# Layer 1's filters of a pair in alternating row groups, and 24 chunks of sender rows fetched row by row

## The chip, the core and the metric

The kernel runs on one core of one Trainium2 chip, in one launch. The metric is the device time of that launch in microseconds (us); smaller is better. The engines are PE (TensorE, matmuls), DVE (VectorE), ACT (ScalarE), POOL (GpSimd) and SP (SyncE, which only issues transfers). "PEld" in the profile is TensorE's weight load, "SPq", "ACTq" and "DVEq" are work of an engine's own sequencer, such as a DMA issue or a register load.

## The reference

Two layers of message passing over the same graph, 6,250 nodes of 128 channels and 100,000 edges whose receivers `dst` are sorted. Each layer's output is added to its input and normalised over the channels.

```python
# layer 0
h = x @ W_lin.T
basis = gaussian_smearing(edge_weight)                 # 50 values for an edge
ef = shifted_softplus(basis @ Wf1 + bf1) @ Wf2 + bf2   # the edge's filter
agg = segment_sum(h[src] * ef, dst)
x = layernorm(x + shifted_softplus(agg @ Wm1 + bm1) @ Wm2 + bm2)
# layer 1: s = 32 scalar channels, v = 32 vectors of 3
emb = radial_embedding(edge_weight)                    # 8 values for an edge
g = silu(silu(emb @ mlp_w0 + mlp_b0) @ mlp_w1 + mlp_b1)
w = (g @ mlp_w2 + mlp_b2).reshape(-1, 4, 32)           # the edge's four filters
ss, vv = (s @ W_up0)[src], (v @ W_up1)[src]            # scaled
Y = direction of the edge, times sqrt(3)
messages = w0*ss, w1*ss*Y, w2*vv, w3*(vv . Y)          # 256 values for an edge
x = layernorm(x + (segment_sum(messages, dst) @ W_out) / 16)
```

## The kernel before

**Edges.** The edges are padded to 100,352. A chunk is 128 edges, one for each partition; a half is four chunks (512 edges), a pair two halves. There are 784 chunks, 196 halves and 98 pairs, in order of the receiver, so that a half's receivers lie within a window of 128 nodes. Where they don't, another branch does the work; with these inputs it doesn't run.

**The rows of the senders.** Before each layer a table with a row of 128 float32 (512 bytes) for each node is in HBM: `h_dram` for layer 0, `v_dram` for layer 1. POOL's `gather` (L472) goes through the halves and issues one indirect DMA for each chunk (L481), which takes the 128 indices from `senders` and brings 128 rows into `sent[:, n % 4, j, :]`. There are four slots of a half each; before half n POOL waits until the message of half n - 4 is done (`msg`).

**Layer 0, for each half.** SP's `move_basis` (L546) loads the lengths of a pair of halves, four DMAs (L558, L561), and stores two pieces of the finished basis for layer 1 (L568). It waits (L113) until TensorE has read the buffer two pairs before. ScalarE makes the basis (L681, L684). TensorE multiplies it (`hidden0`, L890: eight instructions for the two halves of a pair, in alternating row groups, as the halves lie in partitions 0 to 49 and 64 to 113). VectorE and ScalarE apply the softplus, TensorE makes the filter (L838 and the bias, L840), VectorE the message (`msg0`, L1231), TensorE sums the messages over a window (`window_sums`, L853), VectorE adds the window to `sums` (L1205).

**Layer 1, for each pair.** SP loads the embedding (`load_embedding`, L583). TensorE's `hidden1` (L909) and `second1` (L917) make the two hidden layers for both halves at once, each product in a bank of its own, with ScalarE's silu behind each (L740, L747). The halves lie in partitions 0 to 63 and 64 to 127 of `h2`. For each half TensorE's `filter1` (L920) makes the filters, VectorE's `msg1` the messages (L1242 to L1266), TensorE sums them, two products of four chunks (L853). A float32 matmul appears as two instructions in the trace. `filter1` waits for the second silu of its pair and for the message of the half that held its bank:

```python
rows = slice(p * HIDDEN, (p + 1) * HIDDEN)          # p is the half's parity
products(filtB[p], HALF_CHUNKS, P, lambda j: h2[rows, g, j * P:(j + 1) * P],
         w2_sb[rows, :], 2).then_inc(L1["filt"], 1)
```

**Order.** Each engine's program is written out step by step. At step h of layer 1 TensorE does `hidden1(h)` where h is even and `second1(h - 1)` where it is odd, then `filter1(h - 3)`, then `window_sums(h - 5)`; VectorE does the window of h - 6 and the message of h - 4; ScalarE the first silu of a pair at even steps and the second at odd ones. When the receivers of a unit of 512 nodes are complete, its dense work is put between the steps (`early_at`); in layer 1 that is `output_unit` on TensorE (banks 6 and 7 in turn), `statistics` and `done_unit` on VectorE and `root` on ScalarE, which loads two tables of functions.

Of the kernel before, what the change touches and what calls it, by code (L numbers as in the profile page):

```python
# [30 lines left out]
P = 128  # L31
# [30 lines left out]
class Counter:  # L62
# [3 lines left out]
    def __init__(self, eng=None, it=0):  # L66
        self.eng, self.it, self.known = eng, it, {}
# [55 lines left out]
def for_halves(eng, iterations, step, behind, alone=()):  # L123
# [3 lines left out]
    for n, here in enumerate(written):  # L127
# [3 lines left out]
        if end > here + 1:  # L131
            with eng.Fori(here + 1, end) as it:
                counter = Counter(eng, it)
                for s in range(SLOTS):
                    step(Half(s, count, counter))
# [58 lines left out]

def complete_after(edges, nodes, halves):
# [6 lines left out]
def build(nc, x, src, dst, edge_attr, edge_weight, W_lin, Wf1, bf1, Wf2, bf2, Wm1, bm1, Wm2, bm2,  # L202
# [18 lines left out]
    all_windows = width // WINDOW  # L221
    assert chans == P and pairs <= P and all_windows % 2 == 0
# [23 lines left out]
    ones_bf = sb("ones_bf", [3, P], BF16)  # L246
# [19 lines left out]
    bias3 = sb("bias3", [3, 3, P], BF16)  # L266
# [18 lines left out]
    sent = sb("sent", [P, SLOTS, HALF_CHUNKS, P])  # L285
    basis = sb("basis", [P, 2, HALF])
# [37 lines left out]
    filtB = quads[2:4]  # L324
    winps = bank[4:6]
# [12 lines left out]
    d_x, d_bases, d_up = sems("d_x", len(units)), sem("d_bases"), sem("d_up")  # L338
# [42 lines left out]

    every = [{k: sems(f"every{n}_{k}", 2) for k in ("onehot", "window", "added")} for n in range(2)]
# [5 lines left out]
    def ways_at(h):  # L388

        return h.rel - 8 if h.counter.eng is None and 8 <= h.rel < 8 + 14 else None  # L390

# [31 lines left out]
    def _(pool):  # L423
# [48 lines left out]
        def gather(sm, table):  # L472
# [14 lines left out]
        gather(L0, h_dram)  # L487

        pool.wait_ge(s_table, 16 * len(units))
        gather(L1, v_dram)  # L490
# [3 lines left out]
    def _(sp):  # L494
        sp.dma_start(W_lin_sb[:], W_lin).then_inc(d_wlin, 16)

        def load_features(u):
# [3 lines left out]
                         rows.rearrange("(t p) c -> p t c", p=u.rows)).then_inc(d_x[u.rel], 16)  # L501
# [25 lines left out]

        def load_layer1_weights():
            sp.wait_ge(s_blocks, 1)
            for s in range(2):  # L530
# [15 lines left out]
        def move_basis(h):  # L546
# [25 lines left out]
            if h.rel == 6:  # L572
                load_layer1_weights()
        sp.wait_ge(s_const, 8)
# [34 lines left out]
    def _(act):  # L609
# [85 lines left out]

        def layer0(h):

            if h.parity == 0 and h.real():
# [18 lines left out]
            if u is not None:  # L717
                root(dense0, u)
        act.wait_ge(s_weights, 1)
        all_halves(iterations, layer0, 4)  # L720
# [14 lines left out]
        def layer1(h):  # L735
            if h.parity == 0 and h.real():
# [4 lines left out]
            if h.parity == 1:  # L741
                b = h.before(1)
                if b.real():
# [3 lines left out]
                    a.activation(h2[:, g, :], bank[1][:], ACT.Silu, bias=b1_c)\  # L747
                        .then_inc(L1["act2"], 1)
            u = early_at(h.rel - 8)
            if u is not None:  # L750
# [3 lines left out]
                a.preload_act_table_set("silu_and_others")  # L754
        all_halves(iterations, layer1, 1)
# [8 lines left out]
    def _(pe):  # L764
# [23 lines left out]
        def turn_unit(sm, u):  # L788
            pe.wait_ge(d_x[u.rel], 16)
# [44 lines left out]
        def products(out_bank, n_tiles, rows, lhs, weight, which):  # L834


            for j in range(n_tiles):
                t_.matmul(out_bank[0:rows, j, :], lhs(j), weight, start=(j == 0), stop=False,  # L838
                          skip_group_check=True)
            return t_.matmul(out_bank[0:rows, 0:n_tiles, :], ones_bf[:, 0:rows],  # L840
                             bias3[:, which:which + 1, :].broadcast_to([3, n_tiles, P]),
# [62 lines left out]
        def hidden1(h):  # L904
# [3 lines left out]
            wait(pe, L1["act1"], b.pair_upto())  # L908
# [3 lines left out]
        def second1(h):  # L912
            g = h.pair_slot
            wait(pe, L1["act1"], h.pair_upto())
            b = h.before(2)
            wait(pe, L1["act2"], b.pair_upto())
            t_.matmul(bank[1][:, :], w1_sb[:], h1[:, g, :], start=True, stop=True)\  # L917
                .then_inc(L1["filt2"], 1)

        def filter1(h):  # L920
            p, g = h.parity, h.pair_slot
            b = h.before(2)
            wait(pe, L1["msg"], b.upto())
            wait(pe, L1["act2"], h.pair_upto())
            rows = slice(p * HIDDEN, (p + 1) * HIDDEN)
            products(filtB[p], HALF_CHUNKS, P, lambda j: h2[rows, g, j * P:(j + 1) * P],
                     w2_sb[rows, :], 2).then_inc(L1["filt"], 1)
# [28 lines left out]
        def up_unit(sm, u, out_quads):  # L956

            wait(pe, sm["copied"], u.upto())
            pe.wait_ge(d_up, 16 * 18)
# [73 lines left out]
        def layer1(h):  # L1033
# [6 lines left out]
            if b.real():  # L1040
# [601 lines left out]
```

## Time and profile before

| | |
|---|---|
| time, median of 3 runs | 2052.5 us (2051.0 to 2055.72) |
| the profiled execution's own time | 2056.81 us |
| its span, first to last instruction | 2055.0 us |
| mean granted clock of TensorE | 0.860 of full speed |
| busy share of the span | PE 88%, PEld 66%, DVE 69%, ACT 31%, POOL 73% |
| first and last gather of layer 0 start at | 40.2 and 1017.9 us |
| first and last gather of layer 1 start at | 1045.6 and 2034.0 us |

The profile is one execution. Its span leaves out what lies around the program, 1.81 us here. A busy share is an average over stages: layer 0 is the first half of the span, layer 1 the second. Matmuls are pipelined, so PE's busy time is not PE at its peak. A row with "SPq" or "ACTq" is the time that an engine's sequencer took to issue a transfer, not the transfer's own time.

### The profile page before, as it was taken

How to read it: one execution, taken by the hardware profiler on the slowest of the kernel's cores; microseconds unless marked ns; L12 is line 12 of the kernel's file. 1: busy time of each engine (PE TensorE's matmuls, PEld its weight loads, DVE VectorE, ACT ScalarE, POOL GpSimd, SP SyncE). 2: the span in 40 equal slices, each digit the busy share in tenths (PEclk: the TensorE clock that was granted, in tenths of full speed). 3: DMA queues.
4: the chain of work that ended last, by engine and by line, in shares of the span. 5: the costliest groups of instructions: out<-in, count | busy, mean ns of one | idle time of the engine just before them, and what ended most of it. 6: DMA issues, size and time to landing. Idle time of an engine off the chain costs nothing.

```text
span 2055.0 us, 30184 instructions
## 1 busy us (share of the span) xinstructions
PE 1813.6 (88%) x10130; PEld 1359.9 (66%) x10130; DVE 1410.7 (69%) x3184; ACT 635.9 (31%) x951; POOL 1497.0 (73%) x1610
## 2 busy tenths in 40 slices
PE   5877778778887888888789999999999999999997
PEld 4655666556665566666547777777777777777775
DVE  4785555656566666666556876777676777787876
ACT  4544443444444444444331111111111111121221
POOL 5777777777777777777647777777777777777774
PEclk8888788888889788788868998998888899899998
DMA  7322222222222222222311222222222212122231
GB/s 200 104 80 79 81 85 79 80 79 80 80 83 82 75 84 80 80 80 80 104 48 54 56 57 57 57 57 56 56 57 57 55 53 55 55 57 58 57 108 46
DMA packets 99487, 150.69 MB, mean 73 GB/s; under 512 B 33916, under 2 KB 59174, under 8 KB 99230
## 3 DMA queue, kind: packets, MB, share of 16 engines
q0 software_dynamic: 50656, 103.11, 18.7%
q1 hardware_dynamic: 48336, 43.56, 7.0%
q10 hardware_dynamic: 336, 2.01, 0.3%
q8 instruction: 87, 1.43, 0.3%
q14 instruction: 72, 0.59, 0.1%
HBM read 135.33 MB, written 13.21 MB: 72 GB/s over the span
## 4 chain that ended last, share of the span: by engine, by line
PE 47%; POOL 35%; issue 13%; DVE 3%; DMA 2%; SPq 0%; ACT 0%; DVEq 0%; ACTq 0%
POOL sent L481 35%; PE bank L853 21%; PE bank L838 11%; PE bank L917 5%; PE bank L909 5%; PE bank L840 3%; PE bank L1023 1%; PE bank L937 1%; DMA sent<-up_table,senders 1%; PE bank L890 0%; DMA x_sb<-in_x 0%; DMA radial_embedding<-basis 0%; DMA basis<-near_lengths 0%; PE bank L800 0%; DVE onehot L1192 0%
## 5 line engine op out<-in xcount | busy, mean ns | idle before, releaser
L481 POOL DMA_INDIRECT sent<-up_table,senders x784 | 739.7, 944 | 276.4 <-issue 228.9
L481 POOL DMA_INDIRECT sent<-h_table,senders x784 | 739.9, 944 | 259.9 <-issue 237.5
L853 PE MATMUL bank<-onehot,msg 128*128 128x128 f32 x4704 | 745.6, 318 | 8.7 <-DVE msg L1266 4.7
L853 PEld LDWEIGHTS bank<-onehot,msg 128*128 128x128 f32 x4704 | 662.3, 222 | 120.1 <-issue 107.9
L838 PE MATMUL bank<-Wf_sb,hid 128*128 128x128 f32 x1568 | 262.3, 320 | 173.3 <-DVE msg L1231 171.2
L838 PEld LDWEIGHTS bank<-Wf_sb,hid 128*128 128x128 f32 x1568 | 229.7, 225 | 199.4 <-DVE msg L1231 196.3
L1231 DVE TENSOR_TENSOR msg<-bank,sent 128x512 f32<-128x512 f32 x196 | 135.4, 691 | 306.4 <-issue 271.5
L838 PEld LDWEIGHTS bank<-w_sb,h 64*128 64x128 f32 x1568 | 192.5, 190 | 168.6 <-issue 155.1
L1205 DVE TENSOR_TENSOR sums<-sums,bank 128x128 f32 (+1 forms) x392 | 136.9, 349 | 221.6 <-PE bank L853 218.7
L1192 DVE TENSOR_TENSOR onehot<-relT,bank 128x512 f32<-128x512 f32 x392 | 265.9, 678 | 8.4 <-PE bank L853 8.1
L691 ACT ACTIVATE soft<-soft 128x512 f32<-128x512 f32 x196 | 122.9, 627 | 440.6 <-DVE soft L1212 440.6
L838 PE MATMUL bank<-w_sb,h 64*128 64x128 f32 x1568 | 230.5, 288 | 4.3 <-DVE msg L1266 4.3
L747 ACT ACTIVATE h<-bank,cols 128x512 f32<-128x512 f32 x98 | 67.3, 687 | 439.3 <-PE bank L917 439.3
L740 ACT ACTIVATE h<-bank,cols 128x512 f32<-128x512 f32 x98 | 67.3, 687 | 366.4 <-PE bank L909 366.4
L840 PE MATMUL bank<-bias,ones_bf 3*128 3x512 bf16 x405 | 167.8, 414 | 0.0
L1212 DVE TENSOR_SCALAR soft<-bank,cols 128x512 f32<-128x512 f32 x196 | 145.2, 741 | 16.5 <-PE bank L890 11.3
L890 PE MATMUL bank<-basis,Wf_sb 50*128 50x256 f32 x784 | 143.2, 496 | 13.0 <-ACT basis L684 13.0
L1221 DVE SCALAR_TENSOR_TENSOR hid<-bank,cols,soft 128x512 f32<-128x512 f32 x196 | 145.9, 745 | 8.5 <-ACT soft L693 8.5
L693 ACT ACTIVATE soft<-soft,half_const 128x512 f32<-128x512 f32 x196 | 141.4, 721 | 6.4
L1247 DVE TENSOR_TENSOR dots<-sent,bank 128x384 f32<-128x384 f32 x196 | 108.5, 554 | 34.1 <-DMA sent<-up_table,senders 28.3
L890 PEld LDWEIGHTS bank<-basis,Wf_sb 50*128 50x128 f32 x784 | 83.9, 230 | 63.6 <-issue 40.8
L917 PE MATMUL bank<-h,w_sb 128*128 128x512 f32 x196 | 124.4, 723 | 1.6 <-ACT h L740 1.6
(140 smaller groups left out, 1416.4 us busy)
## 6 DMA issues: line engine op xcount, KB each, us to landing
basis<-in_edge_weight SPq DMA_DIRECT2D x196, 100.0 KB
sent<-h_table,senders POOLq DMA_INDIRECT x784
sent<-up_table,senders POOLq DMA_INDIRECT x784, 2.5
basis<-near_lengths SPq DMA_DIRECT2D x196, 16.0 KB
radial_embedding<-basis SPq DMA_DIRECT2D x196, 16.0 KB
emb_in<-radial_embedding SPq DMA_DIRECT2D x98, 32.0 KB
x_sb<-in_x SPq DMA_DIRECT2D x12, 256.0 KB, 7.2
h_table<-h SPq DMA_DIRECT2D x12, 256.0 KB, 3.7
```

What stands on the lines that cost most here:

```text
L481: pool.indirect_dma_start(sent[:, n % SLOTS, j, :], None, table, bass.IndirectOffsetOnAxis(pick, 0))\
L693: a.activation(tile_, tile_, ACT.Ln, scale=0.5, bias=half_const[:, :])\
L838: t_.matmul(out_bank[0:rows, j, :], lhs(j), weight, start=(j == 0), stop=False, skip_group_check=True)
L840: return t_.matmul(out_bank[0:rows, 0:n_tiles, :], ones_bf[:, 0:rows], bias3[:, which:which + 1, :].broadcast_to([3, n_tiles, P]), start=F ...
L853: last = t_.matmul(ps[:, k, :], msg[:, p, j, k * P:(k + 1) * P], onehot[:, p, j, :], start=(j == 0), stop=(j == HALF_CHUNKS - 1))
L890: last = t_.matmul(filtA[q.slot][:, cs], Wf1_sb[rows, :], basis[rows, q.pair_slot, cs], start=True, stop=True, skip_group_check=True)
L917: t_.matmul(bank[1][:, :], w1_sb[:], h1[:, g, :], start=True, stop=True)\
L1192: v.tensor_tensor(onehot[:, p], by_chunk(relT, h).rearrange("p (j a) -> p j a", a=1) .broadcast_to([P, HALF_CHUNKS, WINDOW]), numbers[p].r ...
L1205: v.tensor_tensor(here, here, ps[:, 0:outputs, :], ALU.add).then_inc(sm["added"], 1)
L1212: v.tensor_scalar(soft[:, p, :], filtA[h.slot][:, :], bf1_c, EXP_CAP, ALU.add, ALU.min)\
L1221: v.scalar_tensor_tensor(out=hid[:, p, :], in0=filtA[h.slot][:, :], scalar=bf1_s, in1=soft[:, p, :], op0=ALU.add, op1=ALU.max)\
L1231: v.tensor_tensor(msg[:, p, :, 0:P], filtB[0], sent[:, h.slot], ALU.mult)\
```

## The change

**Rows.** 24 chunks are no longer gathered by POOL: eight of layer 0 and eight of layer 1 (chunk 3 of a half, every 22 halves, from half 40) by SP, and eight of layer 1 (chunk 2, every 20 halves, from half 38) by ScalarE. `fetch_rows` loads up to seven indices into registers and issues one DMA of one row of 512 bytes for each, into a buffer `by_rows` (two for each engine). SP does 12 rows at a time, behind each pair's basis or embedding loads; ScalarE six or seven at the end of each step of layer 1. Two steps after its half ScalarE copies a complete buffer into `sent` (`place_rows`); VectorE's message waits for that copy and for 48 or 32 counts of POOL's gathers in place of 64.

**Filters.** `filter1` does a pair at once, its matmuls in turn from partitions 0 to 63 and 64 to 127, with four banks for the filters in place of two; the bias has a second copy at partitions 64 to 66, which three more small DMAs load. Both hidden products of a pair share bank 0, so `hidden1` waits for the second silu of the pair before. The outputs of a unit have bank 7 (the last unit bank 0) and wait for the unit before.

**Small things.** The loads of the features signal two units at a time; POOL clears a part of `unit_in` behind `sums`, and ScalarE and VectorE wait for that.

```diff
+    row_halves = [Rows(0, "sp", 3, 16, 22, 12, halves),   # layer, engine, chunk, start,
+                  Rows(1, "sp", 3, 16, 22, 12, halves),   # halves apart, rows at a time
+                  Rows(1, "act", 2, 16, 20, 13, halves)]
+    by_rows = {e: sb(f"by_rows_{e}", [P, 2, P]) for e in sorted({r.engine for r in row_halves})}
+    filt1 = [quads[i] for i in (1, 2, 3, 6)]
+    def output_bank(u):
+        return quads[0 if u is units[-1] else 7]
+    def fetch_rows(eng, engine_type, r, table, some, k):
+        if len(some) == 0:
+            return
+        if some[0] == 0:
+            wait(eng, s_placed[r], k - 1)
+        pair, column = r.place(k)
+        for first in range(some[0], some[-1] + 1, 7):
+            now = range(first, min(first + 7, some[-1] + 1))
+            _, numbers_now = nc.values_load_multi_w_load_instructions(
+                src_i[pair:pair + 1, column + now[0]:column + now[-1] + 1], ...)
+            for i, number in zip(now, numbers_now):
+                eng.dma_start(by_rows[r.engine][i:i + 1, k % 2, :], table[bass.ds(number, 1), :])\
+                    .then_inc(d_by_rows[r][k % 2], 16)
...
+        g.memset(unit_in[:, 0:2], 0.0).then_inc(s_cleared, 1)        # POOL
...
                 for j in range(HALF_CHUNKS):                         # POOL, gather
+                    if j in chunks_by_rows(layer, n):
+                        continue
...
-                         rows.rearrange("(t p) c -> p t c", p=u.rows)).then_inc(d_x[u.rel], 16)
+                         rows.rearrange("(t p) c -> p t c", p=u.rows)).then_inc(d_x[u.rel // 2], 16)
...
+            for part in range(3):                                    # SP, load_layer1_weights
+                sp.dma_start(bias3[HIDDEN + part:HIDDEN + part + 1, 2, :],
+                             bparts[:, part, 2 * P:3 * P]).then_inc(d_up, 16)
...
+            if h.real():                                             # SP, move_basis
+                own_rows(0, h.rel, h_dram)
...
             load_embedding(Half(n, halves))                          # SP, layer 1
+            if n % 2 == 0:
+                own_rows(1, n, v_dram)
...
+        def place_rows(layer, sm, n):                                # ScalarE
+            for r in rows_of_layer(layer):
+                k = r.number(n)
+                if k is None:
+                    continue
+                wait(act, d_by_rows[r][k % 2], (k // 2 + 1) * P * 16)
+                wait(act, sm["msg"], n - SLOTS + 1)
+                a.activation(sent[:, n % SLOTS, r.chunk, :], by_rows[r.engine][:, k % 2, :],
+                             ACT.Copy).then_inc(s_placed[r], 1)
...
         def layer1(h):                                               # ScalarE
+            place_rows(1, L1, h.rel - 2)
...
-                    a.activation(h2[:, g, :], bank[1][:], ACT.Silu, bias=b1_c)\
+                    a.activation(h2[:, g, :], bank[0][:], ACT.Silu, bias=b1_c)\
...
+            own_rows(1, h, v_dram)
...
-            wait(pe, L1["act1"], b.pair_upto())                      # TensorE, hidden1
+            wait(pe, L1["act2"], b.pair_upto())
...
+            for j in range(HALF_CHUNKS):                             # TensorE, filter1
+                for q in (h, o):
+                    rows = slice(q.parity * HIDDEN, (q.parity + 1) * HIDDEN)
+                    t_.matmul(filt1[q.slot][:, j, :], h2[rows, g, j * P:(j + 1) * P],
+                              w2_sb[rows, :], start=(j == 0), stop=False, skip_group_check=True)
+            for q in (h, o):
+                three = slice(q.parity * HIDDEN, q.parity * HIDDEN + 3)
+                t_.matmul(filt1[q.slot], ones_bf[three, :],
+                          bias3[three, 2:3, :].broadcast_to([3, HALF_CHUNKS, P]),
+                          start=False, stop=True, skip_group_check=True).then_inc(L1["filt"], 1)
...
-            if b.real():                                             # TensorE, step of layer 1
+            if b.parity == 0 and b.real():
                 filter1(b)
...
-                wait(pe, s_done, u.upto(2))
-                output_unit(dense1, u, quads[6 + u.slot])
+                wait(pe, s_done, u.upto(1))
+                output_unit(dense1, u, output_bank(u))
...
-            wait(dve, L1["landed"][h.slot], h.uses(64))              # VectorE, msg1; msg0 alike
+            rows_there(1, L1, h)
```

## Rows read from the trace of the kernel before

**Rows 1.** The page's part 4: shares of the chain that ended last, by engine.

```profile
PE 47%; POOL 35%; issue 13%; DVE 3%; DMA 2%; SPq 0%; ACT 0%; DVEq 0%; ACTq 0%
```

**Rows 2.** Busy time by stretch, with granted clock, DMA share and GB/s.

```profile
400.00:600.00 200.00, 160.77 (x899) 121.63 (x898) 125.61 (x234) 85.81 (x128) 151.23 (x161) 0.84 0.28 81
1400.00:1600.00 200.00, 200.00 (x1059) 150.82 (x1058) 141.47 (x365) 31.82 (x46) 151.23 (x161) 0.84 0.21 57
```

**Rows 3.** The gather's line 481: count, min/median/max ns, first and last start.

```profile
L481 POOL DMA_INDIRECT sent<-h_table,senders x784: 940/944/1039, 40.2 to 1017.9; - x196
L481 POOL DMA_INDIRECT sent<-up_table,senders x784: 938/944/961, 1045.6 to 2034.0; - x196
```

**Rows 4.** What POOL waited for over the whole run: us, times, longest.

```profile
POOL sent L481 <- DVE relT L1111: 21.2, 1, 21.2
POOL sent L481 <- DVE msg L1266: 20.7, 32, 2.4
```

**Rows 5.** Timeline of TensorE, layer 1, a fast pair: start us, us.

```profile
1301.99 1.02 PE L917 MATMUL bank<-h,w_sb 128*128 128x512 f32 x2
1302.94 1.16 PE L838 MATMUL bank<-w_sb,h 64*128 64x128 f32 x8
1304.03 0.38 PE L840 MATMUL bank<-bias,ones_bf 3*128 3x512 bf16 x1
1304.34 2.05 PE L853 MATMUL bank<-onehot,msg 128*128 128x128 f32 x16
...
1310.67 1.02 PE L917 MATMUL bank<-h,w_sb 128*128 128x512 f32 x2
```

**Rows 6.** Timeline of TensorE, layer 1, a slow pair.

```profile
1484.66 1.16 PE L838 MATMUL bank<-w_sb,h 64*128 64x128 f32 x8
...
1494.99 1.16 PE L838 MATMUL bank<-w_sb,h 64*128 64x128 f32 x8
```

**Rows 7.** Timeline in layer 0: the first product's matmuls, in alternating row groups.

```profile
505.10 0.73 PEld L890 LDWEIGHTS bank<-basis,Wf_sb 50*128 50x128 f32 x8 [0.23 <-issue]
505.10 1.14 PE L890 MATMUL bank<-basis,Wf_sb 50*128 50x256 f32 x8
```

**Rows 8.** Timeline of SP's own DMA issues, at the start and in layer 0.

```profile
2.87 14.10 SPq L500 DMA_DIRECT2D x_sb<-in_x  x11
...
39.19 1.88 SPq L523 DMA_DIRECT2D bias<-bparts  x3
41.19 0.44 SPq L558 DMA_DIRECT2D basis<-in_edge_weight  x1
...
499.79 0.29 SPq L558 DMA_DIRECT2D basis<-in_edge_weight  x1
500.12 0.30 SPq L561 DMA_DIRECT2D basis<-near_lengths  x1
```

**Rows 9.** Register loads and address arithmetic on VectorE's sequencer, by line.

```profile
L1274 DVEq TENSOR_LOAD <-bases x100: 520/964/2279, 52.5 to 2039.4; - x100
...
L1599 DVEq TENSOR_LOAD <-sorted_flag x1: 333/333/333, 1045.4 to 1045.4; - x1
...
L1205 DVEq FUSED_REGOPS  x392: 46/46/46, 68.3 to 2044.0; - x196
```

**Rows 10.** Timeline of ScalarE: an activation and the DMA issue behind it.

```profile
45.99 0.81 ACT L684 ACTIVATE basis<-basis,exp_bias,exp_scale 122x512 f32<-122x512 f32 x1
46.00 0.32 ACTq L704 DMA_DIRECT2D sums<-in_edge_attr  x1
```

**Rows 11.** SP's own waits in layer 0: us in total, times, longest.

```profile
SPq L113 <- PE bank L890: 632.4, 93, 11.7
```

**Rows 12.** Groups by line: a memset on POOL.

```profile
L442 POOL MEMSET basis<- 128x1024 f32 x1 | 1.0, 951 | 0.1
```

**Rows 13.** Timeline after SP's load of layer 1's weights.

```profile
74.59 0.72 ACT L681 ACTIVATE basis<-basis,neg_centers 122x512 f32<-122x512 f32 x1 [6.85 <-DMA basis<-near_lengths]
...
75.33 0.94 POOL L481 DMA_INDIRECT sent<-h_table,senders  x1 [0.30 <-DVE msg L1231]
```

More of the change, by code:

```diff
@@ L192, in each_unit, with __init__, number, iterations @@
     for_units(eng, nodes, own, 0)
+class Rows:
+    def __init__(self, layer, engine, chunk, start, apart, rows, halves):
+        self.layer, self.engine, self.chunk = layer, engine, chunk
+        self.start, self.apart, self.rows = start, apart, rows
+        self.first = start + apart + 2
+        self.count = (halves - 2 - self.first) // apart + 1
+        assert apart % 2 == 0 and apart // 2 * rows >= P
+    def number(self, n):
+        k, rest = divmod(n - self.first, self.apart)
+        return k if rest == 0 and 0 <= k < self.count else None
+    def iterations(self):
+        return [(self.first + k * self.apart) // SLOTS for k in range(self.count)]
+    def place(self, k):
+        n = self.first + k * self.apart
+        return n // 2, n % 2 * HALF + self.chunk * P
+    def of_pair(self, n):
+        k, rest = divmod(n - self.start, self.apart)
+        if not 0 <= k < self.count:
+            return None, range(0)
+        return k, range(min(rest // 2 * self.rows, P), min((rest // 2 + 1) * self.rows, P))
 def complete_after(edges, nodes, halves):
@@ L470, in table_stored, with gather @@
                 pool.wait_ge(sm["stored"][s], stores_of(s))
-        def gather(sm, table):
+        def gather(sm, table, layer):
             for n in range(halves):
@@ L486, in _ @@
         table_stored(table0)
-        gather(L0, h_dram)
+        gather(L0, h_dram, 0)
         pool.wait_ge(s_table, 16 * len(units))
-        gather(L1, v_dram)
+        gather(L1, v_dram, 1)
     @block.sync
@@ L1223, in soft0, with rows_there @@
                 .then_inc(L0["soft"], 1)
+        def rows_there(layer, sm, h):
+            last = h.counter.start * SLOTS + h.rel
+            fewer = sum(len(chunks_by_rows(layer, n)) for n in range(h.slot, last + 1, SLOTS))
+            wait(dve, sm["landed"][h.slot],
+                 h.counter.value(64, (h.rel // SLOTS + 1) * 64 - 16 * fewer))
+            for r in rows_of_layer(layer):
+                if h.counter.eng is None and r.number(h.rel) is not None:
+                    wait(dve, s_placed[r], r.number(h.rel) + 1)
         def msg0(h):
@@ L1227, in msg0 @@
             wait(dve, L0["filt"], h.upto())
-            wait(dve, L0["landed"][h.slot], h.uses(64))
+            rows_there(0, L0, h)
             b = h.before(2)
@@ L1592, in _ @@
                 dve.sem_inc(every[0]["added"][q], 1)
-            for_halves(dve, iterations, layer0_any, 0, range(2, 6))
+            for_halves(dve, iterations, layer0_any, 0,
+                       itertools.chain(range(2, 6), *(r.iterations() for r in rows_of_layer(0))))
             units_any()
```

91 lines of the change are left out of this document (63 added, 28 removed).

## The prediction, made before the changed kernel ran

> **What bounds the kernel now.** I read four views, from the coarse to the fine. The chain of waits gives TensorE the largest share and POOL the second, 47% and 35% [rows 1]; that alone would make TensorE the thing to relieve. The windows say otherwise. In both layers POOL is busy for the same 151.23 of 200 us, with the same 161 instructions, while TensorE goes from 161 us in layer 0 to all 200 in layer 1 [rows 2]: POOL's pace does not change when TensorE's load does. The reader should see in the gather's line that each of the 784 gathers of a layer takes 0.944 us on POOL, and that the first and the last of layer 0 start 977.7 us apart: 1.249 us each, 0.944 of work and 0.30 between two [rows 3]. In layer 1 the same count takes 988.4 us, 1.262 each, 10.7 us more. POOL's waits there say where those come from: 32 waits for the vector engine's messages, 20.7 us in all with the ordinary 0.30 in each [rows 4]. So POOL's issue of gathers is the bound of both layers, and in layer 1 something holds it back by about 10.7 us.
>
> That something is TensorE. In a fast stretch a pair of halves takes it 8.68 us [rows 5], in a slow one 10.33 [rows 6], with a mean granted clock of 0.84 over that window [rows 2], that is, time at 1.2 GHz between stretches at 2.4. POOL's pace for a pair (8 gathers) is 9.99 us. TensorE loses ground in slow pairs and regains it in fast ones, and only where it falls four halves behind does POOL wait.
>
> **Part 1, the gathers that go.** Layer 0 loses 8 gathers, layer 1 loses 16. At 1.249 us each that is 10.0 and 20.0 us, as long as POOL stays the bound. DMA engines are busy 0.28 and 0.21 of these windows [rows 2], so I see no bound in the transfers themselves.
>
> **Part 2, the filters in alternating row groups.** In the fast pair eight instructions of a filter and its bias take 1.40 us (1302.94 to 1304.34), 2.80 for the pair [rows 5]. The trace has one place where matmuls alternate between row groups, the first product of layer 0: eight of 256 columns in 1.14 us, 0.143 each, against 0.475 for 512 columns, or 0.238 for 256, in the product that does not alternate [rows 5, 7]; a ratio of 0.60. Its weight loads take 0.73 us for eight [rows 7], so 16 take at least 1.46. I take that, with the two biases overlapped at 0.35: 1.81 us, 1.0 saved in a pair. The bounds are no gain, if weight loads do not overlap, and 1.1, the ratio on the whole. TensorE's mean pair of 10.09 us (988.4 over 98) becomes 9.1, under POOL's new 9.79 (768 gathers over 98 pairs); 0.3 would do. POOL's 10.7 us of waiting then go too.
>
> The Trainium skill (TensorE: Matmul & The Clock Gate, Part 3) models two such tiles as one matmul and some 4 ns, a ratio of 0.5, which would save 1.4 us a pair. The trace's 0.60 is short of that; POOL would be the bound by either.
>
> **Part 3, the rows that come.** Each of the 24 chunks now costs 128 DMA issues, with a register load for at most seven indices and an address computed for each. No row shows such an issue, so I bound it. SP's plain issues follow each other at 0.33 us [rows 8]; three copies within one partition, the nearest in shape, took 1.88 us, 0.63 each [rows 8]. They came first after a pause, and the basis load behind them still took 0.44 in place of 0.29 [rows 8], so part of it may be a cold start. Address arithmetic is 0.05, a register load 0.33 alone and 0.96 in the median where the vector engine runs ahead of it [rows 9]. A row costs 0.38 to 0.68; being between the two, I take the middle, 0.53, and 0.52 for a load, the least that the load of several values took [rows 9].
>
> On SP in layer 0 one chunk is spread over eleven pairs. These hold 66 issues of its own (21.8 us), 128 rows (67.8) and 21 loads (10.9): 100.5 us. POOL needs 87 gathers for them, 108.7 us. So SP fits with 8 us left; with rows at 0.68 it needs 119.7 and does not, and the crossing is at 0.59 a row. Behind the rows on SP stand the next pair's basis loads, for which ScalarE waits, then TensorE; what covers them today is SP's 632 us of waiting, 6.8 for each of 93 pairs [rows 11]. In layer 1 SP has one load a pair and fits at any of these prices (87.0 + 10.9 + 3.6 = 101.5 of 107 us).
>
> The Trainium skill (DMA: Bandwidth & Descriptors, Latency and other measured facts) puts a register load at about 0.6 us at least. The trace has one of 0.33, so that floor does not hold here; with 0.6 SP's sum would be 102.2.
>
> On ScalarE in layer 1 a chunk is spread over ten pairs: 128 rows and 20 loads, 78.2 us, against 78.1 gathers, 97.5 us. It fits; at 0.68 a row and 0.96 a load it needs 106.2 and does not. A DMA issue starts 0.01 us after the activation in front of it starts [rows 10], so issues run beside the activations, but a later activation queues behind them. The second activation of a pair comes six rows and a load after the first: 3.7 us, 5.3 with both activations at 0.8 [rows 10]. One bank now holds both products, so the next pair's first product waits for it; TensorE has a second product, the filters and two windows before that, 0.95 + 1.81 + 4.1 = 6.9 us [rows 5]. Covered, by 1.6 us.
>
> **Part 4, the small edits.** ScalarE's copies into place wait for rows whose last fetch is four or five halves old, and for the message of the half that held the slot; behind them stand the basis or the first activation. They come 24 times, two halves ahead of use: nothing. The new memset is like the basis memset, 0.95 us [rows 12], in the 21.2 us in which POOL waits before its first gather [rows 4]; uncovered it would cost those 0.95. Features waited for two units at a time: the first product starts one load later, but the table's stores stand behind all 13 loads on SP, so nothing; if they were not the later ones, one load's 1.28 us (14.10 for eleven) [rows 8]. The outputs' single bank: units finish at least eight halves apart, and one needs three. Three bias copies join the weight loads of layer 1 on SP, 1.9 us [rows 8]; just behind them ScalarE waits 6.85 us for a basis load, and POOL's next gather starts as a message frees its slot [rows 13]. There is no cover there: +1.9.
>
> **The sum.** -10.0 - 20.0 - 10.7 + 1.9 = -38.8 us. The profiled execution took 2056.8 us, so 2018.0; the median of the runs shown is 4.3 lower, so 2014.
>
> **The rivals.** *SP becomes layer 0's bound* (slower). The place is the basis loads; the price is the row. At 0.68 each block of eleven pairs takes 119.7 us where it took 109.9, eight times: +78, less 30.7 from layer 1: 2100. The nearest row in shape speaks for it, the basis loads' 0.29 and 0.30 [rows 8] against. Between 0.59 and 0.63 SP is the bound and the kernel is still faster; from 0.63 it is slower. *ScalarE becomes layer 1's bound* (slower). At 106.2 against 100.9 us before, eight times: +42, less 1 from the pairs without rows and 8.1 from layer 0: 2085. For it: a register load may have to wait for what runs before it, as the vector engine's median shows. *TensorE isn't relieved*: the row groups overlap nothing, layer 1 keeps its 988.4 us, and only layer 0 gains: 2044. Against it stand the 0.60 of layer 0's first product. *Both SP and ScalarE fall behind*: 2052.5 + 78 + 41 = 2172.
>
> **Chances and range.** The forecast 0.58; SP 0.18, a third of it below 0.63 a row; ScalarE 0.10; TensorE 0.09; both 0.05. About 0.2% is what a measurement of this kernel can tell from no change, 4 us here. Faster: 0.58 + 0.06 + 0.09 less a little near zero, 0.70; same 0.04; slower 0.26. The forecast's own range is 2007 (no cost at the weight loads, and the best of the runs) to 2030 (half of the waits left, some stalls). Down to 0.2 left out, the range takes in TensorE's case, SP's up to break-even and the lower part of the slower ones: 2006 to 2070.
>
> **What would show it.** Right: POOL's gathers are 776 and 768, still some 1.249 us apart in both layers, with almost no wait for messages; SP's row issues, with arithmetic, are under 0.59 us apart, and SP still waits for the first product in layer 0; a pair's filters take 1.8 us of TensorE, which now waits for messages in layer 1. Wrong: SP never waits in layer 0 and POOL waits for layer 0's messages; or ScalarE's second activation comes late and TensorE's first product of a pair waits for it; or the filters still take 2.8 us. The number falls first with the price of a row.

## The result, and the profile after

The changed kernel took 2021.9 us in the median of four runs (2018.0 to 2025.5), the kernel before 2054.1 beside it (2051.0 to 2056.9): a ratio of 0.986, 95% interval 0.984 to 0.988. Forecast were 2014 and a range of 2006 to 2070. The profiled execution took 2020.94 us, its span 2018.9, 36.1 less than the span before.

The chain of waits, for [rows 1]:

```profile
POOL 67%; issue 23%; PE 5%; DVE 3%; DMA 2%; ACT 1%; SPq 0%; DVEq 0%; ACTq 0%
```

Busy time of the engines in the two stretches of [rows 2], with the same columns:

```profile
400.00:600.00 200.00, 158.69 (x899) 120.36 (x898) 127.56 (x237) 87.14 (x132) 151.09 (x161) 0.84 0.29 83
1400.00:1600.00 200.00, 171.55 (x1157) 124.40 (x1155) 150.10 (x394) 35.10 (x53) 150.99 (x160) 0.93 0.21 59
```

TensorE has gone from the head of the chain to 5%. In layer 1 it is busy 172 of 200 us where it was busy all of them, and POOL's 151 have not moved. The gather's line, for [rows 3]:

```profile
L554 POOL DMA_INDIRECT sent<-h_table,senders x776: 938/944/1296, 37.8 to 1008.1; - x194
L554 POOL DMA_INDIRECT sent<-up_table,senders x768: 940/944/961, 1038.2 to 1995.9; - x192
```

What POOL waited for over the whole run, for [rows 4]:

```profile
POOL sent L554 <- DMA up_table<-sums: 29.1, 1, 29.1
POOL sent L554 <- DMA h_table<-h: 18.4, 1, 18.4
POOL sent L554 <- DVE msg L1373: 3.6, 5, 2.3
POOL sent L554 <- DVE msg L1408: 2.1, 7, 0.3
```

Layer 1 went from 988.4 to 957.7 us between its first and last gather, and none of its seven waits for a message is above the ordinary 0.3. Layer 0's gathers began 2.4 us earlier (37.8 for 40.2), and POOL lost that again at some 65 us. Two timelines of POOL, before and after:

```profile
64.09 0.94 POOL L481 DMA_INDIRECT sent<-h_table,senders  x1 [0.30 <-issue]
65.34 0.94 POOL L481 DMA_INDIRECT sent<-h_table,senders  x1 [0.30 <-issue]
```

```profile
62.16 0.94 POOL L554 DMA_INDIRECT sent<-h_table,senders  x1 [0.30 <-issue]
65.45 0.94 POOL L554 DMA_INDIRECT sent<-h_table,senders  x1 [2.35 <-DVE msg L1373]
```

Before, POOL came to 65.3 us without a pause; now it stands there for the message of an early half. From there to the end the 36.1 us are: layer 0 from 65 us to its last gather -9.8 (942.7 for 952.5), from there to layer 1's first gather +2.3 (30.0 for 27.7), layer 1 -30.7, behind the last gather +2.0 (23.0 for 21.0), and 0.1 at the start.

### The profile page after: what moved, and what is told of

Same layout as the page of the kernel before. It is cut to its first block, busy times and chain, and to the rows that moved or that the text cites. A ratio compares the mean times of both kernels' runs of the same rounds, so it can differ in the third digit from the quotient of the medians.

```text
span 2018.9 us, 39761 instructions
## 1 busy us (share of the span) xinstructions
PE 1646.4 (82%) x10130; PEld 1225.8 (61%) x10130; DVE 1406.5 (70%) x3184; ACT 642.7 (32%) x975; POOL 1475.4 (73%) x1587
## 4 chain that ended last, share of the span: by engine, by line
POOL 67%; issue 23%; PE 5%; DVE 3%; DMA 2%; ACT 1%; SPq 0%; DVEq 0%; ACTq 0%
POOL sent L554 67%; PE bank L964 1%; DMA sent<-up_table,senders 1%; PE bank L979 1%; DMA x_sb<-in_x 0%; PE bank L1069 0%; PE bank L1016 0%; DMA radial_embedding<-basis 0%; PE bank L1041 0%; PE bank L1035 0%; PE bank L966 0%; DMA sent<-h_table,senders 0%; DVE msg L1373 0%; PE bank L926 0%; DMA basis<-near_lengths 0%
## 5 line engine op out<-in xcount | busy, mean ns | idle before, releaser
L554 POOL DMA_INDIRECT sent<-up_table,senders x768 | 724.7, 944 | 263.1 <-issue 231.9
L979 PE MATMUL bank<-onehot,msg 128*128 128x128 f32 x4704 | 717.6, 309 | 115.3 <-DVE msg L1408 107.1
L979 PEld LDWEIGHTS bank<-onehot,msg 128*128 128x128 f32 x4704 | 639.3, 216 | 283.2 <-DVE msg L1408 180.3
L1053 PEld LDWEIGHTS bank<-w_sb,h 64*128 64x128 f32 x1568 | 98.6, 193 | 83.6 <-issue 63.0
L1041 PE MATMUL bank<-h,w_sb 128*128 128x512 f32 x196 | 115.9, 677 | 14.7 <-ACT h L865 14.5
L1035 PE MATMUL bank<-emb_in,w_sb 16*128 16x512 f32 x196 | 112.8, 656 | 12.2 <-ACT h L872 10.0
L1053 PE MATMUL bank<-w_sb,h 64*128 64x128 f32 x1568 | 117.6, 291 | 0.0
```

The costliest lines, as they stand in the source:

```text
L554: pool.indirect_dma_start(sent[:, n % SLOTS, j, :], None, table, bass.IndirectOffsetOnAxis(pick, 0))\
L979: last = t_.matmul(ps[:, k, :], msg[:, p, j, k * P:(k + 1) * P], onehot[:, p, j, :], start=(j == 0), stop=(j == HALF_CHUNKS - 1))
L1053: t_.matmul(filt1[q.slot][:, j, :], h2[rows, g, j * P:(j + 1) * P], w2_sb[rows, :], start=(j == 0), stop=False, skip_group_check=True)
```

## The experiments

Each run's ratio is to the kernel before beside it, whose median lay between 2048.7 and 2053.2 us; runs that did not stand side by side are compared by their ratios.

**The small edits alone, and the kernel before once more.** The first is the changed kernel without rows and with the filters, banks and waits of before.

```
-    row_halves = [Rows(0, "sp", 3, 16, 22, 12, halves), ...]
+    row_halves = []
...
-    filter1, hidden1, second1, output_bank of the changed kernel
+    those of the kernel before
```

> The small edits alone: the run with the rows alone, less its rows. Filters, banks and waits of layer 1 are those of the kernel before; what is left of the change is the three bias copies, the added memset, features awaited two units at a time and the order of two waits. The filters alone had come to within 2 us of the kernel before where 9 were expected. Theory: the small edits cost the difference, some 5 us (their profile showed 2.5 more between the layers, 1.5 more behind the last gather): 2058 (1.0025). Rival: they cost nothing, 2053 (1.000), and the filters alone simply have less to give, since POOL's 10.7 us of waiting in the profiled execution of the kernel before, 4 above its median, is more than it waits in most executions.

> The kernel before once more, for a second profile of it. Theory of the rival just named: where this execution is nearer the median of 2053, POOL's waits for messages in layer 1 sum to less than the 20.7 us (10.7 beyond the ordinary 0.30 each) of the first profile, by about as much as the time is shorter, and the stretches between the layers and behind the last gather are 27 to 30 and 21 to 24 us as in the changed kernels, that is, their spread is the executions' own. Theory of the small edits: these two stretches are 27.8 and 21.0 again, within 0.3.

The small edits alone: 2052.9 us, ratio 1.0014 (1.0005 to 1.0023): 1 to 5 us slower, some 3, between the two theories. The kernel before, profiled a second time, took 2047.3, as short as the shortest of its other executions beside it (2047.3 to 2053.3). The gather's line of layer 1, of the small edits alone and then of this execution, and POOL's waits in the latter from 1040 us on:

```profile
L552 POOL DMA_INDIRECT sent<-up_table,senders x784: 938/944/961, 1048.7 to 2030.9; - x196
L481 POOL DMA_INDIRECT sent<-up_table,senders x784: 938/944/957, 1047.9 to 2025.4; - x196
```

```profile
POOL sent L481 <- DMA up_table<-sums: 29.3, 1, 29.3
POOL sent L481 <- DVE msg L1266: 6.4, 21, 0.3
```

977.5 us for 784 gathers, 1.248 each: here POOL was not held back at all. With the small edits alone, whose TensorE does the same work in layer 1, it is 982.2, 4.7 more. So the waiting is 10.7, 4.7 or nothing in three profiles, the most in the longest execution; the 10.7 us of [rows 4] belonged to the one that was profiled first. The 2.3 us between the layers are the executions' own spread too (1047.9 less 1017.7 is 30.2 here, as in the changed kernel). The stretch behind the last gather is 20.1 us here, which neither theory had.

**The filters alone**: the changed kernel with `row_halves = []`.

> The changed kernel without its row fetches: all 784 gathers of each layer go back to POOL; the alternating filters and the small edits stay. My theory: POOL's issue of a gather (1.249 us) bounds both layers, so relieving TensorE takes off only the 10.7 us that POOL waited in layer 1, less 1.9 for the bias copies: 9 us off the kernel before's median, 2045 of 2054 (ratio 0.996), the gathers of both layers 1.249 us apart. Rival, TensorE bounds layer 1 as its share of the chain suggests: 1.4 us saved in each of 98 pairs come off the end, 137 us, near 1917 (0.933). Second rival, the alternation relieves nothing: 2056 (1.001).

2051.2 us, ratio 0.9992 (0.9982 to 1.0001).

```profile
L552 POOL DMA_INDIRECT sent<-h_table,senders x784: 940/945/1308, 38.5 to 1019.5; - x196
L552 POOL DMA_INDIRECT sent<-up_table,senders x784: 940/945/962, 1049.7 to 2028.2; - x196
```

Layer 1 takes 978.5 us, POOL's own pace, and what the second profile of the kernel before has without the filters. TensorE as the bound (1917) is out. Of the 9 us expected, 1.6 came, and even that is at the edge of what can be told from nothing. Against the small edits alone it is about 4.5, good to some 3 us either way. That is what the waiting in most executions is worth by this estimate, and the 4.7 of the profile above is near it; 10.7 is not.

**The rows alone**: filters, banks and waits of before, rows as in the changed kernel.

> The rows alone: row fetches and small edits as in the changed kernel, but layer 1's filters, their banks and the two waits around them as in the kernel before. My theory: layer 0 keeps its 10 us; layer 1 has 768 gathers but stays at TensorE's pace of 10.1 us a pair, 988 us; with the bias copies' 1.9 the sum is 8 off, 2046 (0.996). Rival, TensorE's 10.7 us were only stalls between its clock's levels and POOL's pace is what counts: layer 1 comes to 958 or a few more, 2022 to 2030 (0.985 to 0.988).

2034.5 us in the median, but from 2023.7 to 2047.9; ratio 0.989 (0.987 to 0.991). Neither number holds. The profiled run is the slowest of them: layer 1 takes 979.2 us for 768 gathers. A window of it:

```profile
1500.00:1700.00 200.00, 200.00 (x1074) 150.91 (x1074) 144.12 (x372) 33.12 (x51) 146.57 (x156) 0.85 0.22 57
```

TensorE is busy throughout and POOL issues 156 gathers where it could issue 160. So with rows TensorE is layer 1's bound if it isn't relieved, but its pace isn't the 10.09 us a pair that I took: that number held POOL's own pace. It is 9.99 in this execution (979.2 over 98 pairs); the others are not profiled, and by their times it is down to POOL's own 9.79 in the shortest, an estimate. The longest execution has the lowest mean clock (0.859) and the shortest the highest (0.880).

**Without alternation.** A pair's filters at once, but eight matmuls of one half and then eight of the other.

```
-            for j in range(HALF_CHUNKS):
-                for q in (h, o):
+            for q in (h, o):
+                for j in range(HALF_CHUNKS):
```

> The changed kernel, but the 16 filter matmuls of a pair are issued as eight of one half and then eight of the other, so that neighbours share their row group. Everything else is kept: the filters of a pair at one time, their banks, the rows. My theory: the alternation is what relieves TensorE; without it the filters cost 2.8 us a pair again instead of 1.4, TensorE is back at some 10.1 us a pair and holds POOL to 988 us or a little more in layer 1 instead of 958: 30 us more than the changed kernel, near 2052 (0.999). Rival, the gain came from computing a pair's filters at once, or the rows alone give it: no change from the changed kernel, 2022 (0.985).

2022.9 us, 0.985 (0.983 to 0.987): the time of the changed kernel. My theory falls. The filters in TensorE's timeline, and a window of this kernel:

```profile
1507.20 1.71 PE L1053 MATMUL bank<-w_sb,h 64*128 64x128 f32 x16
1508.84 0.39 PE L1057 MATMUL bank<-bias,ones_bf 3*128 3x512 bf16 x2
```

```profile
1500.00:1700.00 200.00, 180.18 (x1158) 134.80 (x1158) 151.99 (x404) 37.48 (x56) 151.10 (x161) 0.95 0.23 59
```

The same of the changed kernel:

```profile
1498.69 1.16 PE L1053 MATMUL bank<-w_sb,h 64*128 64x128 f32 x16
1499.79 0.39 PE L1057 MATMUL bank<-bias,ones_bf 3*128 3x512 bf16 x2
1500.11 2.05 PE L979 MATMUL bank<-onehot,msg 128*128 128x128 f32 x16
```

```profile
1500.00:1700.00 200.00, 170.37 (x1163) 124.34 (x1162) 151.85 (x404) 37.48 (x56) 150.99 (x161) 0.95 0.21 59
```

Sixteen matmuls in a row take 1.64 us from start to start even without alternation, 2.03 with the biases; with it 1.10 and 1.42; before, two groups of eight with their biases took 2.80 [rows 5]. The alternation gives 0.6 us more, which TensorE only waits away.

The starts of the single matmuls in the traces say why a pair gains without alternation. In the changed kernel they come two by two, 7 ns between the two and about 0.11 us to the next two (0.21 behind the first). In this run they form two equal series of eight in the same steps, which I read as the two halves, and the second series begins 0.554 us after the first, when the last three of the first (at 0.660, 0.772 and 0.883) have not started. So the two row groups overlap for about half of their time here too: this run makes the overlap smaller without taking it away. The next run takes it away.

**Each half on its own, with the new banks.**

```
-            if b.parity == 0 and b.real():
+            if b.real():
                 filter1(b)       # eight matmuls of half b into filt1[b.slot], then its bias
```

> The changed kernel, with its four filter banks and its single bank for both hidden products, but each half's eight filter matmuls issued on their own, two windows apart, as in the kernel before. It parts the two things that remain of the filter change after the order was found not to matter. Theory, what counts is that sixteen matmuls follow each other (1.64 us in the run with the halves in turn, twice 1.09 in the run with the rows alone): TensorE is again at 2.8 us of filters a pair and the time is that of the rows alone, 2030 to 2036 (0.990). Rival, what counts is the four banks in place of two, which let TensorE run two halves further ahead of the vector engine: the time of the changed kernel, 2022 (0.985).

2041.8 us (2028.4 to 2054.2), 0.9955 (0.993 to 0.998), and neither number holds. The chain of the profiled execution, which is one of the two longest:

```profile
PE 48%; POOL 33%; issue 12%; DVE 2%; ACTq 1%; DMA 1%; ACT 1%; SPq 1%; DVEq 0%
```

TensorE is at its head again. From the changed kernel this run differs only in that each half's matmuls are issued on their own, so it is their following each other that relieves TensorE, and the banks of the change without it do not. It is slower than the rows alone, and that I have not taken apart: besides the four filter banks it has the single bank for both hidden products and the outputs' single bank, with their waits.

**Smaller loads on SP.** At most four indices to a load in layer 0, three loads for twelve rows in place of two.

```
-        for first in range(some[0], some[-1] + 1, 7):
-            now = range(first, min(first + 7, some[-1] + 1))
+        most = 4 if (r.engine, r.layer) == ("sp", 0) else 7
+        for first in range(some[0], some[-1] + 1, most):
+            now = range(first, min(first + most, some[-1] + 1))
```

> The changed kernel, but SP in layer 0 loads at most four indices at a time instead of seven: three loads for a pair's twelve rows in place of two. This prices a register load on SP, where SP's own waits for the first product have gone from 632 to 20 us, so that next to nothing covers it. Theory: a load costs 1.4 to 1.6 us with the gap behind it, as the trace of the changed kernel has it (1.28 in the median), a pair on SP takes 11.8 us in place of 10.3, and SP becomes layer 0's bound: about 11 more loads in each of eight blocks of eleven pairs, 16 us a block, of which a few are covered: 100 to 130 us slower than the changed kernel, 2120 to 2150. Rival, the forecast's 0.52 a load: 5.7 us a block, 2025 to 2065. The filter and layer 1 are untouched by it.

2023.5 us: no change. Both theories are wrong about the load. SP's register loads in layer 0 (ns min/median/max) and SP's waits there, in the changed kernel:

```profile
L454 SPq TENSOR_LOAD <-src_i x175: 447/1328/1536, 101.4 to 958.0; - x175
```

```profile
SPq L658 <- ACT basis L778: 15.4, 7, 6.5
SPq L114 <- PE bank L1016: 7.6, 5, 6.0
```

The same in this kernel:

```profile
L455 SPq TENSOR_LOAD <-src_i x255: 459/565/802, 101.0 to 953.7; - x128
```

```profile
SPq L114 <- PE bank L1017: 54.8, 28, 8.3
SPq L659 <- ACT basis L779: 41.3, 24, 8.3
```

More loads cost less in all: a load of four takes 0.57 us, one of seven 1.23 and one of five 1.37 in the median, and SP now waits 96 us in place of 23.

**SP overloaded**: `Rows(0, "sp", 3, 16, 18, 15, halves)`.

> The changed kernel with SP's rows in layer 0 packed closer: a chunk over nine pairs, fifteen rows a pair, loaded as 7, 7 and 1; one more chunk in all (nine). It tests the slower rival of the forecast, that layer 0 follows SP where SP's sum passes POOL's. By the changed kernel's trace nine pairs cost SP 17.9 us for its own issues, 51.2 for 128 rows at 0.40 and some 32 for the loads (1.33 for seven and 0.45 for one, 0.2 behind each): 101 us, and POOL's 71 gathers 88.7. Theory: SP is the bound, each block 12 us longer, nine blocks: 80 to 110 us above the changed kernel, 2100 to 2130. Rival, the fetches are not what layer 0 waits for even then: 2021.

2177.4 us, ratio 1.062. The chain, then a wait of POOL and one of ScalarE over the whole run:

```profile
SPq 37%; POOL 32%; issue 20%; PE 4%; DVE 3%; DMA 3%; ACT 1%; DVEq 0%; POOLq 0%; ACTq 0%
```

```profile
POOL sent L554 <- DVE msg L1373: 178.8, 67, 5.6
```

```profile
ACT basis L775 <- DMA basis<-near_lengths: 616.0, 84, 12.0
```

The slower rival is real, and by the way it was told: ScalarE waits 616 us for basis loads that stand behind SP's rows, and POOL for layer 0's messages. It is some 45 us worse than the upper end of my sum, which took 1.33 us for each load of seven; at fifteen rows a pair most of them take 1.8, which accounts for about that much.

**What a load costs.** The load records of these runs, in order of time, set against the indices that each must take (medians, us; "on four" where the first index's number is a multiple of four):

```
           indices  on four   elsewhere
SP            1        0.54 (any)
SP            4        0.57     1.14
SP            5          -      1.37
SP            7     1.14-1.23   1.79
ScalarE       1          -      0.57
ScalarE       4        0.49     1.12
ScalarE       6        0.97     1.56
ScalarE       7        1.18     1.78
```

So a load costs 0.54 us (SP) or 0.57 (ScalarE) for one index and about 0.2 for each further one, but four that start on a multiple of four count as one: the same four indices take 0.57 or 1.14 us on SP by where they start.

**Two more uses of it.** Eight chunks more for ScalarE in layer 0, `Rows(0, "act", 2, 16, 20, 13, halves)`, with loads of at most four:

> The changed kernel with eight more chunks of layer 0 fetched by ScalarE, as it does in layer 1 (thirteen rows a pair over ten pairs), and with at most four indices to a load everywhere. Theory: POOL still bounds layer 0 if ScalarE keeps up; eight gathers of 1.249 us go, 2012 (0.980). Against it stands ScalarE's own sum: three activations of 0.71 us in a half, six or seven rows at 0.40 and two loads at 0.7, 6.1 us, of which one activation may run beside the issues: 5.4 against POOL's 4.88. Rival: ScalarE becomes layer 0's bound, 0.5 to 1.2 us a half over some 160 halves: 2100 to 2210.

2286.0 us, 1.115 (1.112 to 1.118): the chain is 47% ScalarE's queue and 20% ScalarE; layer 0 takes 1201.8 us. Its rival was right, and too mild: 231 us more than the changed kernel's 970.3, over 80 pairs, make a half 6.3 us where I had summed 5.4. At thirteen rows a pair most loads don't start on a multiple of four, and a load takes 1.0 us in the median, not the 0.7 assumed. Layer 1, whose loads are of four now too, takes 989.5 us between its gathers, 31.8 more than in the changed kernel. Then a version with fewer:

```
Rows(0, "sp", 3, 16, 22, 12), Rows(0, "act", 2, 16, 32, 8),
Rows(1, "sp", 3, 4, 18, 15), Rows(1, "act", 2, 8, 20, 13)      # loads of at most four
```

> A version made to be faster: at most four indices to a load; SP as in the changed kernel in layer 0; ScalarE five chunks in layer 0, eight rows a pair, so that one load of four goes with each half; in layer 1 SP ten chunks (fifteen rows a pair over nine pairs, from the fourth half on) and ScalarE nine (from the eighth half on). Layer 0 has 771 gathers for 776, layer 1 765 for 768. Theory: POOL is the bound of both layers, 8 gathers of 1.249 us less than the changed kernel: 2012 (0.980). ScalarE's half in layer 0 sums to 2.1 + 1.6 + 0.7 = 4.4 us against 4.88, SP's block in layer 1 to 81 us against 87.6. Rival: ScalarE's soft-plus comes late behind the issues, and layer 0 gets slower by 0.2 us or more a half, 2040 or above.

2057.2 us, 1.0035 (1.0022 to 1.0049). Layer 0 gained (965.2 us between its gathers); layer 1 took 999.1. ScalarE's timeline there, in the changed kernel and then in this one:

```profile
1404.13 2.81 ACTq L458 DMA_DIRECT2D by_rows_act<-up_table  x7
1407.05 0.69 ACT L865 ACTIVATE h<-bank,cols 128x512 f32<-128x512 f32 x1 [4.16 <-PE bank L1035]
1408.80 2.42 ACTq L458 DMA_DIRECT2D by_rows_act<-up_table  x6
```

```profile
1401.42 3.74 ACTq L459 DMA_DIRECT2D by_rows_act<-up_table  x6
1405.27 0.69 ACT L873 ACTIVATE h<-bank,cols 128x512 f32<-128x512 f32 x1 [4.52 <-issue]
```

There the activation waits for TensorE, here for ScalarE's own issues, with a second load among six rows. ScalarE is not alone in it. SP has fifteen rows a pair in layer 1 here, most loads of which take 0.95 to 1.14 us, and waits there for the first product 7 times, 48.7 us, where it waited 84 times, 225.4 us, in the changed kernel; the chain has 23% for ScalarE's queue and 12% for SP's. Which of the two costs how much was not taken apart. Neither the theory nor the rival had a loss in layer 1. The next two versions follow from the table above:

```
Rows(0, "sp", 3, 16, 22, 12), Rows(0, "act", 2, 16, 32, 8),
Rows(1, "sp", 3, 4, 16, 16), Rows(1, "act", 2, 8, 18, 16)      # loads of at most eight
Rows(1, "act", 2, 16, 22, 16)                                  # the second: fewer on ScalarE
```

> A second version made to be faster, built on what the loads showed: in the traces so far a load costs 0.49 to 0.57 us for one index and 0.21 for each further one, but four indices that start at a multiple of four count as one. So every load starts at a multiple of eight and takes up to eight. Layer 0: SP's twelve rows a pair as before (loads of 8 and 4), ScalarE five chunks at four rows a half. Layer 1: SP eleven chunks and ScalarE ten, sixteen rows a pair in two loads of eight, over eight and nine pairs. Layer 0 has 771 gathers, layer 1 763. Theory: an aligned load of eight takes 0.7 to 0.8 us; SP's pair in layer 1 is 8.5 us and ScalarE's half 4.1 of work in front of one activation, both under POOL's 9.7 a pair; POOL bounds both layers, ten gathers of 1.249 us less than the changed kernel: 2010 (0.980). Rival: ScalarE, with 8.2 us of fetching and two activations in a pair, falls behind in layer 1 as in the first such version, by 0.1 to 0.5 us in each of some 80 pairs: 2018 to 2050. Second rival, an aligned eight costs 0.5 plus seven times 0.21, 2 us: then both fall behind and it is over 2060.

> The same with ScalarE's sixteen rows a pair in layer 1 spread over eleven pairs (eight chunks, from half 16 on), so that three pairs in eleven have no rows. Layer 1 has 765 gathers. If ScalarE keeps up in the run beside it, this one is 2 to 3 us slower than that, 2012; if ScalarE falls behind there, it should fall behind less here: the eight pairs with rows and the three without sum to 8 x 9.6 + 3 x 1.4 = 81 us against POOL's 107, so POOL bounds again, 2012 (0.981).

2009.3 us, ratio 0.979 (0.977 to 0.980), and 2014.4, 0.981 (0.979 to 0.982). The first beats both kernels, within 1 us of its forecast. The second is 5 us behind it where 2 to 3 were expected, and 2 above its own forecast. Register loads of the first in layer 1:

```profile
L455 SPq TENSOR_LOAD <-src_i x174: 686/780/882, 1043.7 to 1870.2; - x174
L455 ACTq TENSOR_LOAD <-src_i x160: 712/739/880, 1061.4 to 1919.3; - x160
```

Its gathers:

```profile
L555 POOL DMA_INDIRECT sent<-h_table,senders x771: 941/945/1292, 39.7 to 1006.2; - x193
L555 POOL DMA_INDIRECT sent<-up_table,senders x763: 939/945/958, 1034.1 to 1987.1; - x191
```

An aligned load of eight takes 0.74 to 0.78 us here, and POOL's gathers stay 1.25 us apart in both layers, 1534 of them in place of 1544.

## Why the prediction was right, and where it was off

- **POOL's issue bounds both layers**: right. 1.252 and 1.249 us a gather after, and the gathers taken away by rows were worth about that: -9.8 and -19.8 us for 8 and 16, and some 13 to 15 for the ten more of the best version (2009.3 for 2021.9, ratio 0.979 for 0.986).
- **Part 1**, -10.0 and -20.0: measured -9.8, and -19.8 in layer 1 against the execution of before that was not held back (957.7 for 977.5).
- **The 10.7 us of waiting**: the term that was mis-sized. It was one execution's; the filters alone give 1.6 us, some 4.5 without the small edits' cost, and the profile of the small edits alone has 4.7. The prediction saw that this execution lay 4.3 above the median and took the 4.3 off the end, though they were part of the same waits. With 4.5 in its place, the 3 us that the small edits cost in place of 1.9, and no 4.3, the sum is 2052.5 - 10.0 - 20.0 - 4.5 + 3 = 2021. The 4.5 and the 3 are each good to 2 or 3 us only; what they leave together is the 1.6 that the filters alone measured.
- **Part 2**, TensorE's relief: the filters of a pair take 1.42 us, not 1.81, and the sixteen weight loads that I put at 1.46 or more take 0.97 beside the matmuls. The relief is needed, as the rows alone show, but for the rows' sake and not for the waits; and putting a pair's filters together, 2.03 us without alternation, is enough, since the row groups overlap in part even so. The rival "TensorE isn't relieved" (2044) named the right engine and a pace that was too fixed: 2034.5, within 24 us of spread. The Trainium skill (TensorE: Matmul & The Clock Gate, Part 3) models two tiles in different row groups as little more than one. Sixteen alternating matmuls in 1.10 us against eight in 1.09 agree with it; the 0.60 of [rows 7] was too high.
- **Part 3**, SP: the forecast that it fits with a little left was right by two errors of opposite sign. A row costs 0.40 us (ScalarE's seven in 2.81, six in 2.42; SP's 0.41 apart), not 0.53: 15 us less for a chunk. A load costs 1.2 to 1.4, some 1.5 with the gaps around it, not 0.52: 21 us more. The changed kernel's timeline of SP:

```profile
506.83 0.29 SPq L648 DMA_DIRECT2D basis<-in_edge_weight  x1
...
510.40 6.61 SPq L458 DMA_DIRECT2D by_rows_sp<-h_table  x12
517.10 0.29 SPq L648 DMA_DIRECT2D basis<-in_edge_weight  x1
...
520.57 3.77 SPq L458 DMA_DIRECT2D by_rows_sp<-h_table  x8
524.44 0.29 SPq L648 DMA_DIRECT2D basis<-in_edge_weight  x1
...
534.17 0.29 SPq L648 DMA_DIRECT2D basis<-in_edge_weight  x1
```

  Pairs of twelve rows take 10.27 and 9.73 us, one of eight 7.34: eleven pairs 107, not 100.5, of POOL's 108.7. SP's waiting for the first product, 618 of the 632 us of [rows 11] between 100 and 1000 us, is down to 8 there. The margin was some 1.4 us a block where 8 were forecast, and what lay behind it cost 155 us when SP was given three rows a pair and one chunk more. That the forecast held here was luck.
- **ScalarE in layer 1** fits, as forecast; what covers it is the waiting for TensorE's products, and with one load more in each half that is gone (2057, where SP fell behind too).
- **Part 4**: the three bias copies took 2.20 us and put ScalarE's basis off from 74.59 [rows 13] to 76.50, as forecast; but POOL's gather waited only its 0.30, so the +1.9 did not come that way in this execution:

```profile
75.43 0.94 POOL L554 DMA_INDIRECT sent<-h_table,senders  x1 [0.30 <-DVE msg L1373]
76.50 0.72 ACT L775 ACTIVATE basis<-basis,neg_centers 122x512 f32<-122x512 f32 x1 [8.45 <-DMA basis<-near_lengths]
```

  In six of the experiments' profiles POOL waits at 85 to 88 us, 0.1 to 0.7 us beyond its 0.30, which may be what is left of it. The small edits together cost some 3 us; which of them does was not taken apart. Part of it lies in layer 0: with 10.0 us added where eight gathers went, its last gather starts at 1018.1 us in the changed kernel and at 1018.9 to 1020.5 in six experiments with the same rows in layer 0 or none, against 1017.9 and 1017.7 in the two profiles of the kernel before.
- **Not forecast**: the 2.0 us more behind the last gather. The last output product's sixteen matmuls, in the chain of before and then of after:

```profile
2044.60 2.02 PE bank L1023 x16
```

```profile
2006.73 3.71 PE bank L1155 x16
```

  The mean granted clock behind the last gather is 0.73 in place of 0.83: TensorE, relieved, does that product at the lower of its levels, 1.2 GHz (0.50 from 2006.73 to 2010.27 us, where it was 1.00 from 2044.60 to 2046.50 before). In all nine profiles with a pair's filters together the clock there is 0.62 to 0.77, in the five without 0.82 to 0.98.

## What to carry to other kernels

A wait that one profile shows is worth what most executions wait, so look at a second profile before its microseconds go into a sum; a count of instructions on the bound engine is the safer term. Where work moves to an engine with idle time, price the smallest pieces (here the index loads, and where they start) before choosing how many go together. An engine one step behind the bound should get some slack before the bound is shortened: without it the gain comes in some executions and not in others.

## What the hardware showed that I had not expected

- A register load of several indices costs by where it starts: 0.74 us for eight from a multiple of eight (ScalarE), 1.78 for seven that start off a multiple of four. The Trainium skill (DMA: Bandwidth & Descriptors, Latency and other measured facts) gives such loads a floor of about 0.6 us; the 0.49 of four indices on ScalarE is below it, so it does not hold here.
- Sixteen filter matmuls in a row, in two row groups one after the other, take 1.64 us where two separate groups of eight take 2.18: the second row group's start 0.554 us after the first's and run beside them.
- The rows alone, with TensorE hardly ever idle, were granted a mean clock of 0.89 from 1060 to 1980 us and spread over 24 us between six executions; the changed kernel and the one without alternation, idle for 128 and 97 of these 920 us, 0.92 and 0.95, with a spread of 6 to 8 us in four. From 1500 to 1700 us it was 0.85 against 0.95. Idle time alone does not account for the spread: the kernel before, as busy and at 0.89, spread over 11 us in 17 executions.
